# A four-layer graph network on one core: two batches of a pair through the GRU layer in lockstep, with 512-column products

### Which function is being tuned?

```python
# x: (32, 256, 256) float32 (batch, node, feature); adj: (256, 256), symmetric, of 0 and 1
x = layernorm(x + gat(x, W, a, beta, adj))                 # layer 0
def relation(x):                                           # layer 1
    q, k, v = x @ Wq.T, x @ Wk.T, x @ Wv.T
    rel = adj.T * (q @ k.T)
    return (rel / norm(rel, axis=2)) @ v
x = layernorm(x + relation(x))
x = layernorm(x + gcn(x, adj, weight, bias))               # layer 2
def gru(h):                                                # layer 3
    for _ in range(3):
        a = adj @ h;  av = concatenate([a, a])
        z = sigmoid(av @ w3.T + w3_b + h @ u3.T + u3_b)
        r = sigmoid(av @ w4.T + w4_b + h @ u3.T + u3_b)
        hv = tanh(av @ w5.T + w5_b + (r * h) @ u5.T + u5_b)
        h = (1 - z) * h + z * hv
    return h
x = layernorm(x + gru(x))
```

### What does the change do?

The GRU buffers hold both batches side by side, 512 columns, and are divided by the half i of the features instead of by batch. The aggregate is still made of 256-column matmuls. Gates and candidate use one 512-column matmul in place of two with the same weight tile. The candidate is made in the aggregate's banks. The front banks are twice as wide, and relation and value are one product with 512 columns, whose right side is `yT` and `wv` next to each other. The update of h is a product of z and h made ahead (`kept`), a gain and a sum. Small steps of the statistics go from VectorE to GpSimd. All five engines have new orders, with GRU steps of both batches at once; the loop of ScalarE, VectorE, GpSimd and the loads covers turns from 4 on.

```diff
-        pF, pA, pR, pH = banks("front"), banks("aggregate"), banks("gates"), banks("candidate")
+        pF, pA, pR = banks("front", 1024), banks("aggregate"), banks("gates")
...
+            def weighted(o, w, i, ks, right, start, stop):
+                return passes(o, [cut(w, k, i * P, i * P + P) for k in ks], [cut(right, k, 0, BG * N) for k in ks],
+                              start, stop)
...
-            def l1_v(g, b):
-                s = f[b]
-                first(pe, g, c["matrix_lo"], made("wv"))
-                pe.wait_ge(s["rel_masked"], g + 1)
-                product(pF[b], xT[b], wv, D).then_inc(s["front_psum"], 1)
...
+            def l1_rel_and_v(g, b):
+                for i in range(NT):
+                    mm = passes(pF[b][:, i * 512:i * 512 + 512], [cut(xT[b], k, i * P, i * P + P) for k in range(DT)],
+                                [cut(yv[b], k, 0, N + D) for k in range(DT)], True, True)
+                mm.then_inc(s["front_psum"], 1)
...
-            def gate_z(g, b, t):
-                s = f[b]
-                pe.wait_ge(s["r_ready"], 2 * (3 * g + t + 1))
-                product(pR[b], w34, aT[b], N, False, True).then_inc(s["z_psum"], 1)
...
+            def gate_r(g, t, i):
+                pe.wait_ge(h[1]["a_hi"], 3 * g + t + 1)
+                pe.wait_ge(h[1]["a_lo"], 3 * g + t + 1)
+                weighted(pR[i][:, :], w4, i, (1,), aT, False, True).then_inc(h[i]["r_psum"], 1)
...
+            def candidate_a(g, t):
+                for i in range(DT):
+                    weighted(pA[i][:, :], w5, i, (0, 1), aT, True, False)
+
+            def gate_z(g, t, i):
+                pe.wait_ge(h[i]["r_ready"], 3 * g + t + 1)
+                weighted(pR[i][:, :], w34, i, (0, 1), aT, False, True).then_inc(h[i]["z_psum"], 1)
...
 (TensorE, inside a turn)
-                    at(2, candidate_rh, 1, 1)
-                    at(2, gate_r, 0, 2)
-                    at(1, l1_turn_rel, 1)
-                    at(2, candidate_a, 0, 2)
-                    at(2, gate_z, 0, 2)
-                    at(2, h_to_N, 1, 1)
...
+                    at(2, candidate_rh, 0, 1)
+                    at(1, l2_aggregate, 0, adj)
+                    at(2, candidate_rh, 0, 0)
+                    at(1, l2_aggregate, 1, adj)
+                    at(2, h_to_N, 0, 1)
+                    at(1, l2_out, 0)
+                    at(2, h_to_N, 0, 0)
+                    at(1, l2_out, 1)
+                    at(0, l0_s2_rows, 0)
+                    at(2, aggregate, 1, 1, adj)
+                    at(2, aggregate, 1, 0, adj)
...
 (VectorE)
-                dve.tensor_tensor(flat(rh[b]), flat(hv[b]), flat(hT[b]), ALU.subtract).then_inc(f[b]["diff_ready"], 1)
+                dve.scalar_tensor_tensor(keep[:, i, :], tz[:, i, :], -1.0, hT[:, i, :], ALU.add,
+                                         ALU.mult).then_inc(h[i]["keep_ready"], 1)
...
+                dve.scalar_tensor_tensor(hv[:, i, :], tz[:, i, :], 1.0, hv[:, i, :], ALU.add,
+                                         ALU.mult).then_inc(h[i]["gain_ready"], 1)
...
+                dve.scalar_tensor_tensor(hT[:, i, :], keep[:, i, :], -0.5, hv[:, i, :], ALU.mult,
+                                         ALU.add).then_inc(h[i]["h_new"], 1)
```

More of the change, by code:

```diff
@@ L135, in four_layer_gnn_kernel @@
+        mv = both("mv", [P, NT, 2])
+        ln = both("ln", [P, 4, NT])
+        st3 = sb("st3", [P, BG * NT, 6])
+        mv3 = sb("mv3", [P, BG * NT, 2])
+        ln3 = sb("ln3", [P, 4, BG * NT])
         R, SQ = E, E2
         XB = HB
[L139 to L157, removed]
@@ L158, in four_layer_gnn_kernel @@
-        w4_sum, w34_sum, w5_sum = hT[0][:, :, :], hT[1][:, :, :], X3[1][:, :, :]
+        XH = sb("XH", [P, BG * NT, D])
+        XR = sb("XR", [P, BG * NT, D])
+        YO = sb("YO", [P, BG * NT, D])
+        hN = split("hN", [P, DT, BG * NT, P])
+        hT = sb("hT", [P, DT, BG * N])
+        hTs = split("hTs", [P, DT, BG * N])
+        aT = split("aT", [P, DT, BG * N])
+        tr = sb("tr", [P, DT, BG * N])
+        tz = sb("tz", [P, DT, BG * N])
+        rh = sb("rh", [P, DT, BG * N])
+        rhs = split("rhs", [P, DT, BG * N])
@@ L284, in at, with merged @@
+                store(0, 1)
+            def merged(turn):
                 def at(lag, step, *which):
[L285 to L293, removed]
+                    step(turn - lag, *which)
+                at(3, keep_x3, 0)
+                at(3, keep_x3, 1)
+                at(0, load_x, 0)
+                at(0, load_x, 1)
+                at(3, store, 0)
+                at(3, store, 1)
@@ L303, in _ @@
-            merged(G - 1, 0, 1, 2)
+            with sp.Fori(4, G) as i:
+                merged(i)
             last_turns()
@@ new lines, in aggregate @@
+            def aggregate(g, t, i, adj):
+                pe.wait_ge(h[i]["hN_hi"], 3 * g + t + 1)
+                pe.wait_ge(h[i]["hN_lo"], 3 * g + t + 1)
+                pe.wait_ge(h[i]["hT_taken"], g + 1)
+                for b in range(BG):
+                    mm = passes(pA[i][:, b * N:b * N + N],
+                                [(hN[0][:, i, b * NT + k, :], hN[1][:, i, b * NT + k, :]) for k in range(NT)],
+                                [cut(adj, k, 0, N) for k in range(NT)], b == 0, True)
+                mm.then_inc(h[i]["a_psum"], 1)
@@ new lines, in gate_u3_hi, with gate_u3_lo @@
+            def gate_u3_hi(g, t):
+                pe.wait_ge(l["hT_hi"], 3 * g + t + 1)
+                for i in range(DT):
+                    once(pe, h[i]["z_ready"], 3 * g + t)
+                    for k in range(DT):
+                        for w in range(2):
+                            pe.matmul(pR[i][:, :], u3[w][:, k, i * P:i * P + P], hTs[0][:, k, :],
+                                      start=k == 0 and w == 0, stop=False, skip_group_check=True)
+            def gate_u3_lo(g, t):
+                pe.wait_ge(l["hT_lo"], 3 * g + t + 1)
+                for i in range(DT):
+                    for k in range(DT):
+                        pe.matmul(pR[i][:, :], u3[0][:, k, i * P:i * P + P], hTs[1][:, k, :], start=False, stop=False,
+                                  skip_group_check=True)
@@ new lines, in candidate_rh_both, with candidate_rh @@
+            def candidate_rh_both(g, t):
+                pe.wait_ge(h[0]["rh_hi"], 3 * g + t + 1)
+                pe.wait_ge(h[0]["rh_lo"], 3 * g + t + 1)
+                for i in range(DT):
+                    weighted(pA[i][:, :], u5, i, (0,), rhs, False, False)
+            def candidate_rh(g, t, i):
+                pe.wait_ge(h[1]["rh_hi"], 3 * g + t + 1)
+                pe.wait_ge(h[1]["rh_lo"], 3 * g + t + 1)
+                weighted(pA[i][:, :], u5, i, (1,), rhs, False, True).then_inc(h[i]["hv_psum"], 1)
@@ L555, in first_turns @@
-                    l2_aggregate(2, 0, adj); gate_z(1, 0, 1); aggregate(1, 1, 1, adj); l2_out(2, 0)
-                    candidate_rh(1, 0, 1); l1_y(2, 1); gate_u3(1, 1, 1)
-                def merged(turn, *lags):
-                    def at(lag, step, *which):
-                        if lag in lags:
-                            step(turn - lag, *which)
-                    at(2, candidate_a, 1, 1)
-                    at(1, l1_rel, 1)
-                    at(2, h_to_N, 0, 1)
+                    l0_s2_rows(0, 0); l0_s2_rows(0, 1); turn_matrix("gqk"); l0_turn(0, 0); turn_matrix("wv")
@@ new lines, in first_turns, with merged @@
+                    candidate_rh_both(0, 2); candidate_rh(0, 2, 1); candidate_rh(0, 2, 0); l1_y(2, 1)
+                    l1_rel_and_v(2, 0); h_to_N(0, 2, 0); l1_rel_and_v(2, 1); x3_to_T(1, 0); h_to_N(0, 2, 1)
+                def merged(turn):
+                    def at(lag, step, *which):
+                        step(turn - lag, *which)
+                    at(1, l1_turn_rel, 0)
+                    at(2, aggregate, 0, 0, adj)
+                    at(2, x3_to_T, 1)
+                    at(1, l1_out, 0)
+                    at(2, aggregate, 0, 1, adj)
+                    at(1, l1_turn_rel, 1)
+                    at(2, gate_u3_hi, 0)
+                    at(1, l1_out, 1)
+                    at(2, gate_u3_lo, 0)
+                    at(2, gate_r_both, 0)
+                    at(2, gate_r, 0, 1)
+                    at(2, gate_r, 0, 0)
+                    at(2, candidate_a, 0)
+                    at(2, gate_z, 0, 0)
+                    at(2, gate_z, 0, 1)
+                    at(2, candidate_rh_both, 0)
+                    at(2, candidate_rh, 0, 1)
+                    at(1, l2_aggregate, 0, adj)
+                    at(2, candidate_rh, 0, 0)
+                    at(1, l2_aggregate, 1, adj)
+                    at(2, h_to_N, 0, 1)
+                    at(1, l2_out, 0)
[4 more added lines that the diff above has]
+                    at(2, aggregate, 1, 0, adj)
+                    at(2, gate_u3_hi, 1)
+                    at(2, gate_u3_lo, 1)
+                    at(2, gate_r_both, 1)
+                    at(0, l0_s2_rows, 1)
```

(242 more changed lines are left out.)

1021 lines of the change are left out of this document (412 added, 609 removed).

### Where does the old version spend its time?

How to read it: one execution, slowest core, us unless ns; L and a number is a source line. 1 busy time by engine, 2 the same in 40 slices (tenths; PEclk the granted TensorE clock), 3 DMA queues, 4 the chain that set the end, 5 groups by cost and what they waited for, 6 DMA issues and landing times.

```text
span 1322.4 us, 29203 instructions
## 1 busy us (share of the span) xinstructions
PE 1256.5 (95%) x10473; PEld 1236.5 (94%) x10473; DVE 1088.8 (82%) x2629; ACT 911.3 (69%) x2027; POOL 403.6 (31%) x553
## 2 busy tenths in 40 slices
PE   4579999999999999999999999999999999999996
PEld 3579999999999999999999999999999999999986
DVE  7668888888888888888888888888888888888754
ACT  4466776767677676776767677676767767686654
POOL 1322331423324142332424333242333324233200
PEclk9879999999999999999999999999999999999998
DMA  4000010000001000000100000010000001000000
GB/s 143 17 17 17 17 33 1 33 17 24 24 14 34 0 32 16 24 24 3 44 0 32 16 24 24 0 48 0 32 16 24 24 0 40 8 24 8 17 17 18
DMA packets 27124, 29.86 MB, mean 23 GB/s; under 512 B 3280, under 2 KB 22224, under 8 KB 27088
## 3 DMA queue, kind: packets, MB, share of 16 engines
q1 hardware_dynamic: 27088, 29.37, 6.7%
HBM read 12.59 MB, written 8.39 MB: 16 GB/s over the span
## 4 chain that ended last, share of the span: by engine, by line
PE 58%; issue 19%; DVE 9%; POOL 7%; ACT 5%; SPq 1%; DMA 0%; POOLq 0%; ACTq 0%; DVEq 0%
PE front L319 19%; PE gates L319 17%; PE candidate L319 13%; PE aggregate L319 5%; PE aggregate L338 3%; PE front L338 2%; DVE rh L1250 2%; POOL ln L1463 2%; POOL pt_lo L1451 1%; POOL hs_lo L1451 1%; ACT hv L843 1%; DVE hs_lo L1203 1%; DVE hT L1255 1%; ACT X L749 1%; SPq L230 1%
## 5 line engine op out<-in xcount | busy, mean ns | idle before, releaser
L319 PE MATMUL gates<-aT_hi,w_hi 128*128 128x256 f32 x768 | 219.9, 286 | 8.7 <-DVE aT_lo L1090 8.1
L319 PE MATMUL gates<-aT_lo,w_hi 128*128 128x256 f32 x768 | 214.4, 279 | 0.0
L319 PE MATMUL gates<-aT_hi,w_lo 128*128 128x256 f32 x768 | 214.3, 279 | 0.0
L1461 POOL TENSOR_TENSOR ln<-mv,eps 128x2 f32<-128x2 f32 x128 | 42.7, 334 | 525.2 <-DVE ln L1101 522.0
L319 PEld LDWEIGHTS gates<-aT_hi,w_hi 128*128 128x128 f32 x768 | 144.6, 188 | 13.1 <-ACT aT_hi L678 7.0
L843 ACT ACTIVATE hv<-candidate,bh 128x256 f32<-128x256 f32 x192 | 80.5, 470 | 97.6 <-PE candidate L319 97.6
L319 PEld LDWEIGHTS gates<-aT_lo,w_hi 128*128 128x128 f32 x768 | 144.6, 188 | 0.0
L319 PEld LDWEIGHTS gates<-aT_hi,w_lo 128*128 128x128 f32 x768 | 144.3, 188 | 0.0
L749 ACT ACTIVATE X<-Y,ln 128x256 f32<-128x256 f32 x192 | 105.1, 596 | 46.8 <-POOL ln L1465 45.6
L319 PE MATMUL candidate<-aT_hi,w_hi 128*128 128x256 f32 x384 | 111.2, 289 | 0.4 <-issue 0.3
L825 ACT ACTIVATE tr<-gates,br 128x256 f32<-128x256 f32 x192 | 80.1, 468 | 45.4 <-PE gates L319 44.0
(11 more groups left out here) (189 smaller groups left out, 4674.6 us busy)
## 6 DMA issues: line engine op xcount, KB each, us to landing
X<-in_x_dram SPq DMA_DIRECT2D x32, 256.0 KB, 2.7
XR<-X SPq DMA_DIRECT2D x32, 256.0 KB, 2.3
out_dram<-YO SPq DMA_DIRECT2D x32, 256.0 KB, 2.2
tz<-in_L_gnn_w_w_dram SPq DMA_DIRECT2D x1, 512.0 KB, 7.4
tr<-in_L_gnn_w_w_dram SPq DMA_DIRECT2D x1, 512.0 KB, 7.9
rh<-in_L_gnn_w_w_dram SPq DMA_DIRECT2D x1, 512.0 KB, 8.4
hv<-in_L_gnn_W_dram SPq DMA_DIRECT2D x1, 256.0 KB, 2.8
arow<-in_L_gnn_a_dram SPq DMA_DIRECT2D x2, 128.0 KB, 3.7
```

The lines of the kernel that those rows point to most:

```text
L319: mm = pe.matmul(o, l, r, start=start and j == 0, stop=stop and j == len(terms) - 1, skip_group_check=True)
L1461: pool.tensor_tensor(small[:, 0, :], means[:, :, 1], eps[:, :], ALU.add).then_inc(ready, 1)
```

### How long did it take before?

| | before |
|---|---|
| median of 3 runs | 1323.34 us (1322.99 to 1325.23) |
| span of the profiled execution | 1322.4 us |
| TensorE matmul, busy | 1256.5 us (95%), 10473 instructions |
| VectorE, busy | 1088.8 us (82%), 2629 instructions |
| ScalarE, busy | 911.3 us (69%), 2027 instructions |
| GpSimd, busy | 403.6 us (31%), 553 instructions |
| matmuls of gates and candidate with 256 columns | 5760 |
| matmuls of relation and value with 256 columns | 768 |
| TensorE waiting, longest in total | 10.4 us for VectorE's `hs_lo`, 8.4 us for the first load, 8.1 us for VectorE's `aT_lo` |

### What happened to the run time?

New time over old: 0.9972, so close to no change.

The changed kernel takes 1319.56 us (median of 11 runs, 1318.6 to 1321.59) against 1322.99 us for the kernel before in the same series; the ratio is 0.9972 with a 95% interval of 0.9963 to 0.998. That is faster by 3.4 us, where 31 us had been forecast, and outside the forecast range.

A forecast was written before the change was run, and what follows sets the result against it. TensorE, busy 296.86 of 300 us, was taken to bound the loop; 1323 - 36 + 3 + 5 gave about 1295 us, lowered to 1292 with some weight on the load's share; 8 times in 10 between 1268 and 1317.

The forecast's parts named there:

- I take about 0.010 us in each as a cost of the instruction: TensorE matmuls: about 0.010 us of each belongs to the instruction, not its columns; 3264 fewer instructions save 36 us.
- if the cost is one of columns, nothing is gained: TensorE matmuls: if time goes by columns alone, making them twice as wide gains nothing; no chance of its own given.
- The other rival: TensorE matmuls: cost comes from the weight load, better hidden by wide ones, up to 0.021 us each, or 69 us.
- TensorE bounds the loop: In the loop TensorE is busy 296.86 of 300 us, so changing its work moves the end almost one for one.
- 3 us of new waits in the loop: Loop: 3 us allowed for new waits, as no GRU work of a second batch fills the gap from candidate to aggregate.
- The layer-2 and layer-0 products: Loop: both batches' products, some 4 us, placed between candidate and next aggregate, about cover the lockstep's gap.
- The bare steps at the end: After the last front work, without filler: three bare steps at about 1.5 us more each add 5 us.
- The feared outcome: Pair steps: short fillers and late VectorE expose 1.2 us in each of 48, costing 58 us; any slower end: 0.13.

### Why was the prediction wrong?

**The main cause.** The forecast was 31 us and 3.4 us came, because the wide matmul costs what two narrow ones had cost. In the loop of the kernel before, a 256-column matmul of the gates or the candidate came 0.1169 us after the last; in the changed kernel a 512-column one came 0.2332 us after. The 2880 of them save 1.7 us together, and all 3264 reduced the busy time of TensorE by 5.6 us.

**The step that failed: "I take about 0.010 us in each as a cost of the instruction", so 0.223 us for a wide matmul and 36 us in all.** The wide matmul took 0.2332 us, and the 0.010 us between the two, 2880 times, is 29 of the 36 us. (3264 x 0.010 is 33 us; the 36 comes from rounding.) From one width in one place, the excess over 0.107 us cannot be put down to the instruction. The idea itself has a core of truth. A kernel that does nothing but stream matmuls, with all tiles on multiples of 64 bytes, showed 0.0133 us above the columns at 2.4 GHz for float32r matmuls of 256, 384 and 512 columns alike. But the GRU's weights lie 32 bytes off such a multiple. With streams on exactly those places and all else idle, 512 columns took 0.2333 us instead of 0.2268, and 256 took 0.1183 instead of 0.1199: the offset makes wide ones dearer and narrow ones a little cheaper, and takes 10 of the 13 thousandths from each pair. With nothing changed but tile addresses to multiples of 64 bytes, the changed kernel took 1310.8 us, 9 us less, and its gates and candidate came 0.2292 us apart; the kernel before, treated likewise, took 1327.3 us, 4 us more. So the place of the weights hid some 13 of the 16.5 us that the change is worth on aligned tiles.

**What the width was worth by itself, and what the orders cost.** With the new orders and places, but every wide matmul made as two narrow ones, the kernel took 1334.1 us. So in the new orders the width was worth 14.5 us, where 36 had been forecast, and the orders by themselves cost 11 us. The forecast had 8 us for them, 3 in the loop and 5 at the end; that the sum is so near is luck, for the parts are others. In the loop, a pair took 77.2 us with the orders alone, against 77.8 before, so there they gained on balance. Over the whole span, TensorE's idle time was 8 us less in the loop and 9 us more at the start and the end, and its busy time was 9.7 us more: its gates and candidate came 0.1183 us apart instead of 0.1169, which is 8 us, and 38 more of its matmuls fell into stretches at a granted clock of 0.5 (1.2 GHz), which is 4 us, with some 2 us the other way. In the new kernel the narrow halves are read from tiles whose two halves of the contraction lie 2048 bytes apart, not 1024, and the orders differ too; which of these costs the 0.0014 us was not tried. Of the 21.5 us that the width fell short of the forecast, about 13 go with the place of the weights, if the narrow version would lose on aligned tiles what the kernel before lost; that version was not run, and the rest stays open.

**The rival "if the cost is one of columns, nothing is gained" came nearest in time, but not as a rule.** The streams show a fixed part of 0.0133 us beside the columns. The other rival, a gain of up to 69 us from the weight load, found no support: the excess was the same with 256 as with 384 columns.

**TensorE bounds the loop: right.** It is busy 299.91 of 300 us there now. The forecast of 3 us of new waits in the loop had the wrong sign: between 300 and 1100 us from the start the idle time fell by 8.2 us. The kernel before waited there once a turn for VectorE's `aT_lo` and once for `hs_lo`, and the new orders have no wait left. With the new orders and narrow matmuls there was 0.1 us of idle time in the same stretch, so this is the orders' doing. The layer-2 and layer-0 products that stand between candidate and next aggregate do cover the lockstep.

**The bare steps at the end: right in kind, too small.** The forecast was 5 us. From 1100 us on the idle time rose by 5.7 us, with ten waits for the new h of 10.7 us in all where there had been three of 4.2 us. The first 300 us lost another 3.5 us, which had not been thought of. Start and end together ate more than the loop's 8.2 us.

**The feared outcome, 1345 us from steps of the lockstep that no other product covers, did not come.** TensorE is idle for 0.2 of 800 us in the loop.

### What carries over to other kernels?

Before instructions are merged to save a cost for each, measure the wide form once on the tiles that the kernel will use: the distance at one width does not say what part of it belongs to columns. When TensorE is the bound and its float32r tiles begin at odd multiples of 32 bytes, try 64 for the weights with wide matmuls; here it was worth about 9 us, more than the whole rewrite, while the kernel with narrow matmuls lost 4 us by it. The orders that emptied the loop of waits were paid for at the start and the end, so count the idle time of all three stretches.

### What did the runs show of the hardware?

- A stream of float32r matmuls with 512 columns runs at 0.2267 us each with both operands on multiples of 64 bytes, and at 0.2333 us, mostly alternating between 0.232 and 0.235, when the weights lie 32 bytes off. With 256 columns it is the other way round, 0.1199 and 0.1183 us.
- After a wait or a change of width, a 512-column stream on aligned tiles takes up to 0.236 us a matmul at first (0.29 to 0.32 us for the very first after a wait) and settles at 0.227 us after at most ten; one on offset weights was still at 0.233 us after 48. In the aligned kernel's loop the average stays at 0.229 us.
- Values (zeros or data), accumulation, one weight tile or two, and ScalarE, VectorE and GpSimd at work beside it moved the settled distance by no more than 0.0001 us.
- bfloat16 streams of 256 and 512 columns stand 0.0025 us above their columns at 2.4 GHz, float32r streams of 256 to 512 columns 0.0133 us; with 128 columns a float32r stream ran at 0.112 us, hardly faster than with 256 (0.120 us).
- Why an offset of 32 bytes does this, and whether it is the weight load or the moving operand that feels it, was not tried.
